# Decayed attention: the maxima's rows turned with the second diagonal step, copied across by ScalarE, and a lag of 9 score passes

**Trace summary.** How to read it: one execution, slowest core, us unless ns; L and a number is a source line. 1 busy time by engine, 2 the same in 40 slices (tenths; PEclk the granted TensorE clock), 3 DMA queues, 4 the chain that set the end, 5 groups by cost and what they waited for, 6 DMA issues and landing times. The chain is left out here.

```text
span 563.1 us, 10246 instructions; the slowest of 8 cores (553.4 to 563.1 us)
## 1 busy us (share of the span) xinstructions
PE 478.3 (85%) x3476; PEld 300.7 (53%) x3476; DVE 421.3 (75%) x910; ACT 373.7 (66%) x681; POOL 252.7 (45%) x444
## 2 busy tenths in 40 slices
PE   2806999999999999867899899899799687578997
PEld 2501433443344434345788575577657565467786
DVE  3699989989998995277787638577689799973432
ACT  3661888888888888845632557586468699974532
POOL 4277888777778677260000000014103698843200
PEclk9955999999999999999999999899988866857888
DMA  5057734743410003000000000000360000000000
GB/s 146 16 145 200 240 113 114 221 124 107 118 46 1 2 2 113 3 0 2 0 1 0 2 1 1 0 1 1 127 218 0 0 1 1 2 1 1 0 1 9
DMA packets 9732, 29.29 MB, mean 52 GB/s; under 512 B 2512, under 2 KB 3536, under 8 KB 9296
## 3 DMA queue, kind: packets, MB, share of 16 engines
q1 hardware_dynamic: 7948, 26.20, 15.2%
q10 hardware_dynamic: 1348, 1.90, 1.2%
q0 software_dynamic: 384, 0.53, 0.4%
HBM read 23.38 MB, written 5.24 MB: 51 GB/s over the span
## 5 line engine op out<-in xcount | busy, mean ns | idle before, releaser
L1201 ACT ACTIVATE attention_arena<-bank 128x512 f32<-128x512 f32 x256 | 140.6, 596 | 35.6 <-PE bank L1053 29.0
L1182 DVE CUSTOM_DVE_ANT_0 attention_arena<-bank,attention_arena 128x1024 f32<-128x1024 f32 x128 | 149.6, 1221 | 4.4 <-PE bank L1040 3.9
L965 POOL TENSOR_TENSOR attention_arena<-attention_arena 128x256 f32<-128x256 f32 x128 | 76.5, 613 | 22.7 <-DVE attention_arena L1182 21.5
L1119 PE MATMUL bank<-attention_arena 128*32 128x256 f32 x1024 | 81.6, 391 | 0.4 <-ACT attention_arena L1201 0.2
L2013 POOL TENSOR_TENSOR scaled_low<-ffn_tile,scaled_high 128x512 fp32r<-128x512 f32 x8 | 10.3, 1292 | 137.2 <-ACT scaled_high L2077 137.2
L2530 POOL TENSOR_TENSOR mixer_arena<-mixer_arena 128x1536 f32<-128x1536 f32 x15 | 51.5, 3440 | 5.0 <-ACT mixer_arena L2458 5.0
L115 PE MATMUL bank<-ident 128*128 128x128 f32 x340 | 46.7, 293 | 0.0
L115 PEld LDWEIGHTS bank<-ident 128*128 128x128 f32 x340 | 44.6, 208 | 3.8 <-issue 3.3
L1040 PE MATMUL bank<-attention_arena 64*128 64x512 bf16 x128 | 26.6, 416 | 18.9 <-DMA attention_arena<-k_parts 12.1
L1089 PE MATMUL bank<-attention_arena 51*128 51x256 bf16 x384 | 37.6, 274 | 2.8 <-ACT attention_arena L1201 1.3
L1119 PEld LDWEIGHTS bank<-attention_arena 128*32 128x32 f32 x1024 | 20.2, 108 | 34.7 <-ACT attention_arena L1201 23.8
(11 more groups left out here) (407 smaller groups left out, 1038.5 us busy)
## 6 DMA issues: line engine op xcount, KB each, us to landing
late<-exp_w SPq DMA_DIRECT2D x1, 4694.5 KB, 17.2
ffn_tile<-ffn_w SPq DMA_DIRECT2D x2, 1536.0 KB, 8.3
attention_arena<-q_parts SPq DMA_DIRECT2D x16, 96.0 KB
ffn_tile<-q_parts SPq DMA_DIRECT2D x16, 96.0 KB
attention_arena<-before_folded SPq DMA_DIRECT2D x8, 144.0 KB
attention_arena<-q_folded SPq DMA_DIRECT2D x7, 144.0 KB
attention_arena<-after_folded SPq DMA_DIRECT2D x7, 144.0 KB
att_tile<-att_w SPq DMA_DIRECT2D x1, 908.0 KB, 8.7
```

The costliest lines, as they stand in the source:

```text
L965: nc.gpsimd.tensor_tensor(own(k), own(k), t.rowmax[:, k % 32:k % 32 + 1].broadcast_to([P, 2 * P]), ALU.subtract).then_inc(z.lowered, 1)
L1119: mm = nc.tensor.matmul(pv[32 * h:32 * (h + 1), :], t.vstat[g % 2][:, j, h, :], t.probsT[:, b % PROBS, h // 2, h % 2, :], start=(s == 0), ...
L1182: nc.vector.tensor_tensor_reduce(weighted(k), score[k % 2][:, :], t.decay[:, start:start + T], 1.0, NEG, ALU.mult, ALU.max, t.rowmax[:, k ...
L1201: nc.scalar.activation(t.probsT[:, b % PROBS, e].rearrange("p q t -> p (q t)"), tiles[tile_of(b, e) % 3], ACT.Exp).then_inc(z.emptied, 1)
```

**Timings so far.**

| | us |
|---|---|
| median of 3 runs | 562.05 (561.65 to 566.13) |
| profiled execution | 564.93 |
| span of the profiled core (slowest of 8) | 563.1 |
| spans of all cores | 553.4 to 563.1 |
| from 80 to 100 us: TensorE, VectorE, ScalarE, GpSimd busy | 19.91, 18.65, 17.16, 17.77 of 20 |
| from 180 to 200 us: the same | 20.00, 17.82, 17.33, 13.75 of 20 |
| granted TensorE clock from 60 to 240 us | 1.00 |

**Task.**

```python
q = (x @ Wq.T + bq).reshape(B, T, H, hd)      # H = 16, hd = 8, T = 1024
k = (x @ Wk.T + bk).reshape(B, T, H, hd)
v = (x @ Wv.T + bv).reshape(B, T, H, hd)
scores = jnp.einsum('bqhd,bkhd->bhqk', q, k) * hd ** (-0.5)
lag = jnp.abs(idx[:, None] - idx[None, :])
scores = scores * jnp.exp(-alpha * lag)
attn = jax.nn.softmax(scores, axis=-1)        # exp(score - row maximum) / sum
out = jnp.einsum('bhqk,bkhd->bqhd', attn, v)
```

**Modification.**

- LAG is 9 passes instead of 10.
- TensorE turns the maxima's rows at the start of diagonal step 1 and not at the end of step 0, and both halves of step 1 are turned together ahead of the score pass.
- GpSimd makes the three parts in four steps instead of eight instructions and a sign change. The rows of ones in the keys become rows of minus ones.
- For the second place, ScalarE writes its three rows twice, and GpSimd copies three rows instead of six.
- VectorE casts its rows at the same residue of the pass number as before, which is now LAG + 2. GpSimd's unrelated `spreading_rows` moves from pass 3 to pass 5 of a chunk, its copy to the second place one pass earlier.

```diff
-TWO_ONES = float(np.array([0x3F803F80], np.uint32).view(np.float32)[0])
+TWO_MINUS_ONES = float(np.array([0xBF80BF80], np.uint32).view(np.float32)[0])
...
-    LAG, AHEAD, BEHIND = 10, 2, 2
+    LAG, AHEAD, BEHIND = 9, 2, 2
...
+    def other_side(c):
+
+        return t.qf[0:LINE, (c // 4) % 2, :, 1, (c % 4) * 2 * P:(c % 4 + 1) * 2 * P]
...
-                step(nc.gpsimd.tensor_scalar(t.negmax, t.rowmax[:, at:at + CHUNK], -1.0, None, ALU.mult))
-                maxima = t.negmax.rearrange("p (i e q) -> p e q i", i=2, e=2)
-                rest = t.rest8.rearrange("p (e q i) -> p e q i", e=2, q=2)
-                part = lambda e, a: t.lines[:, c % 2, :, :, KT * e + a]
-                for e in range(2):
-                    ins = nc.gpsimd.tensor_copy(part(e, 0), maxima[:, e])
-                step(ins)
...
+                maxima = t.rowmax[:, at:at + CHUNK].rearrange("p (i e q) -> p q i e", i=2, e=2)
+                rest = t.rest8.rearrange("p (q i e) -> p q i e", q=2, i=2)
+                part = lambda a: t.lines[:, c % 2, :, :, a::KT]
+                step(nc.gpsimd.tensor_copy(part(0), maxima))
+                step(nc.gpsimd.tensor_tensor(rest, maxima, part(0), ALU.subtract))
+                step(nc.gpsimd.tensor_copy(part(1), rest))
+                nc.gpsimd.tensor_tensor(part(2), rest, part(1), ALU.subtract).then_inc(z.lines_ready, 1)
...
-                    for e in range(2):
-                        rows = slice(KT * e, KT * e + LINE)
-                        nc.gpsimd.tensor_copy(t.qf[rows, (c // 4) % 2, :, 1, at:at + 2 * P],
-                                              t.qf[rows, (c // 4) % 2, :, 0, at - 2 * P:at]).then_inc(z.lines_spread, 1)
-                        pool.wait_ge(z.lines_spread, spread_before[c] + e + 1)
+                    rows = slice(KT, KT + LINE)
+                    nc.gpsimd.tensor_copy(t.qf[rows, (c // 4) % 2, :, 1, at:at + 2 * P],
+                                          t.qf[rows, (c // 4) % 2, :, 0, at - 2 * P:at]).then_inc(z.lines_spread, 1)
+                    pool.wait_ge(z.lines_spread, spread_before[c + 1])
...
-                    if k % CHUNK == 3:
+                    if k % CHUNK == 5:
                         spreading_rows(m, pool, k // CHUNK * (2 * DS // NCH), 2 * DS // NCH)
...
-                if k - LAG >= 0 and (k - LAG) % QB == 3:
+                if k - LAG >= 0 and (k - LAG) % QB == 2:
                     spread((k - LAG) // QB, k)
...
                 elif s == 1:
+                    turn_lines(c)
                     turn(b, 1, c, 0)
+                    turn(b, 1, c, 1)
                 else:
                     across(b, s, c)
-
-            def rest_of_weights(b):
-                c, s = divmod(b, QB)
-                if s == 0:
-                    turn_lines(c)
-                elif s == 1:
-                    turn(b, 1, c, 1)
...
-                if k >= LAG + 1 and (k - LAG - 1) % CHUNK == 0:
-                    put_lines((k - LAG - 1) // CHUNK)
+                if k >= LAG + 2 and (k - LAG - 2) % CHUNK == 0:
+                    put_lines((k - LAG - 2) // CHUNK)
...
                 act.wait_ge(z.filled, lines_tile(c) + 1)
+                if c % 4 in (1, 2):
+                    nc.scalar.activation(other_side(c), lines_source(c, 0), ACT.Copy)
                 nc.scalar.activation(lines_place(c, 0), lines_source(c, 0), ACT.Copy).then_inc(z.emptied, 1)
```

More of the change, by code:

```diff
@@ L571, in attention_tiles @@
     t.rowmax = take(32)
-    t.negmax, t.rest8 = take(8), take(8)
+    t.rest8 = take(8)
     t.bias = take(2)
@@ L689, in _ @@
         def _(pool):
-            nc.gpsimd.memset(t.kf0_pairs, TWO_ONES)
+            nc.gpsimd.memset(t.kf0_pairs, TWO_MINUS_ONES)
             nc.gpsimd.memset(t.vstat[0][:, :, :, :], 0.0)
@@ L867, in decayed_attention @@
     for c in range(NCH):
-        spread_before.append(spread_before[-1] + (2 if c % 4 in (1, 2) else 0))
+        spread_before.append(spread_before[-1] + (1 if c % 4 in (1, 2) else 0))
     def lines_place(c, e):
@@ L1005, in _ @@
                     pool.wait_ge(m.before_stored, 2 * BEFORE_STORED)
-                    nc.gpsimd.memset(t.kf1_pairs, TWO_ONES)
+                    nc.gpsimd.memset(t.kf1_pairs, TWO_MINUS_ONES)
                     nc.gpsimd.memset(t.vstat[1][:, :, :, :], 0.0).then_inc(z.v_ready, 1)
@@ L1132, in _ @@
                                      m.ident16[:, :].unsqueeze(1).broadcast_to([P, SUP // P, P]), start=True, stop=True)
-                if 0 <= k - LAG < UNITS:
-                    rest_of_weights(k - LAG)
                 if 0 <= k - LAG - BEHIND:
```

**Effect.** Run time went down by 1.3%.

The changed kernel took 554.82 us (median of 4 runs, 553.45 to 559.66) against 561.85 us before: the ratio is 0.987, with a 95% interval of 0.982 to 0.992. The prediction was 560.7 us, 558.0 to 563.0.

The account below looks back on a forecast made before the run. The prediction took ScalarE to bound the attention's across steps and TensorE's queue the diagonal. Its terms, -1.0 + 2.0 - 1.4 - 0.9 = -1.3 us, gave 560.7 us, with a range of 558.0 to 563.0.

Parts of the forecast that it names:

- What bounds: Attention: ScalarE bounds the across steps, twelve exponentials taking 6.78 us back to back; TensorE's unbroken queue bounds the diagonal.
- The joined transposes: Diagonal, eight single chunks: eight transposes in one go let the product end about 0.13 us earlier, -1.0 us in all.
- ScalarE's extra copies: Eight chunks with a second place: two row copies of 0.59 us start the across exponentials 0.25 us later, +2.0 us.
- GpSimd's copies off the path: One such chunk in four: the stall on GpSimd's two copies goes, as one remains and starts earlier, 4 x 0.35 = -1.4 us.
- The shorter lag: Start of the attention: little of the 1.15 us pass is gained, as the first transposes wait for GpSimd's lowering, -0.2 us.
- the earlier rows of the first chunk: First chunk: the rows are ready some 0.9 us earlier, for -0.7 us.

**Why the prediction was wrong.**

The forecast was 560.7 us, a gain of 1.3 us, and the kernel took 554.82 us, a gain of 7.0. The attention runs in 16 chunks, each with two diagonal steps (score columns turned by float32 transposes) and six across steps (scores computed anew); in eight chunks the rows of the maxima are needed in one place ("single" chunks), in eight in two. The main cause of the gain is that TensorE needs 0.29 us less for its work around the diagonal of a chunk (0.27 with two places), and that work bounds the chunk there. With TensorE's old order put back into the changed kernel, a single chunk took 11.12 us again instead of 10.83, one with two places 11.20 instead of 11.00, and the attention 189.3 us instead of 185.9: 3.4 of the attention's 5.2 us. With the new order alone in the kernel before, the attention fell from 191.1 to 188.45 us.

- **What bounds: right for the diagonal, not for the across steps.** The prediction said that ScalarE bounds the across steps and TensorE's unbroken queue the diagonal ones. The across part of a single chunk is 6.81 us before and after; the diagonal part went from 4.31 to 4.02 us, and the period with it. But ScalarE alone does not bound the across steps: in both kernels two exponentials of a pass start 0.49 us apart and the next pass's first one 0.65 us later, 1.14 us in all, where 0.49 twice would be 0.99. By their times the two engines wait for each other there: in the changed kernel the across product starts 0.05 us after the first exponential of the pass before it ends (109.69 after 109.64), and the next first exponential 0.09 us after that product ends. With three tile buffers the code makes them wait so; no run with more buffers was made.

- **The joined transposes, the step that failed, in size and in reach.** From busy times of 1.09 us for a group of eight transposes and 0.66 for each of two groups of four, the prediction took 0.13 us off the diagonal, and only in the eight single chunks: -1.0 us. Those busy times differ by 0.23 us, and what made 0.13 of it is not said. Measured was 0.29 us off the diagonal in single chunks and 0.27 in the others, which took 0.20 off their period, and nothing to speak of in the first and last chunk: 3.4 us in all. Starts of groups, not busy times, give it. The kernel before, in chunk 8:

```profile
146.81 0.40 PE L1063 MATMUL bank<-ident,attention_arena 128*128 128x128 bf16 x4
147.13 0.64 PE L1119 MATMUL bank<-attention_arena 128*32 128x256 f32 x8
147.70 0.66 PE L1053 MATMUL bank<-ident,attention_arena 128*128 128x128 f32 x4
148.29 0.39 PE L1040 MATMUL bank<-attention_arena 64*128 64x512 bf16 x2
148.61 0.66 PE L1053 MATMUL bank<-ident,attention_arena 128*128 128x128 f32 x4
149.20 0.64 PE L1119 MATMUL bank<-attention_arena 128*32 128x256 f32 x8
```

  The two groups of four took 0.59 us each from their start to the next group's, together 1.18; joined they took 0.98 (105.54 to 106.52): 0.20 us. The four small matmuls for the maxima's rows took 0.32 us between a score pass and a product (146.81 to 147.13), and 0.23 us right ahead of the transposes (105.31 to 105.54): 0.09 us. The second of these was not in the sum at all. The two are not quite apart: the other group of eight, with a product ahead of it, took 1.03 us (103.39 to 104.42), so some 0.05 of the 0.20 may belong to the neighbour.

- **ScalarE's extra copies: priced too high.** The prediction laid the copies of 0.59 us end to end with the exponentials and let the across exponentials of these chunks start 0.25 us later than before, +2.0 us in all. They started earlier. In chunk 5 of the changed kernel, one with two places, the first transposes began at 114.22 and the across exponentials at 118.76, 4.54 us later; in a single chunk it was 4.50 us, and before the change 4.79. The first copy came when it was forecast, 2.35 us after the first transposes; from there the prediction's chain of two copies, two exponentials and the save takes 2.7 us, and the measured one took 2.19. The engine starts an instruction before the one ahead of it has ended: copies and exponentials followed each other at 0.50 and 0.47 us while their own times are 0.59 and 0.57. The Trainium skill says the same of ScalarE ("ScalarE: Activation LUTs", section "What ACT_TABLE_LOAD costs": "Back-to-back ACTIVATEs overlap by ≈ 93 ns"); the 0.09 us between 0.59 and 0.50 agree with it. And in single chunks ScalarE waits 0.21 us for TensorE before its save, so a good part of a copy fills a wait. With the copies given back to GpSimd, the second of the two chunks with two places took 10.90 us instead of 11.00: a copy costs 0.10 us of its 0.59. With TensorE's old order it cost nothing: 11.20 us with the copy, and 11.20 in the kernel before without it.

- **GpSimd's copies off the path: right, and its size hangs on TensorE's order.** The prediction gave the end of TensorE's stall 1.4 us, 0.35 in each of four chunks. With TensorE's old order and the rest of the change in place such a chunk went from 11.49 us to 11.20, 0.29 us. With the new order and both copies given back to GpSimd, it took 11.51 us instead of 11.00 and TensorE waited 0.64 us. A faster TensorE alone, in the kernel before, left these chunks at 11.51 us. So the new order is worth nothing there until the copies are out of the way, and then 0.20 us; the single effects don't add up: undone one at a time, the order, the copies, the lag and GpSimd's four steps cost 3.4, 1.7, 0.8 and 0.6 us, 6.5 in all, where the whole is 5.2.

- **The shorter lag: the sum right, its parts wrong.** The prediction gave the lag 0.2 us, since GpSimd lowers the first chunk late, and 0.7 us to the earlier rows of the first chunk. Measured at the second chunk's first transposes, some 0.8 us were gained; with a lag of 10 put back they were 0.8 us later, and with GpSimd's nine instructions put back no later, so the gain is the lag's. TensorE need not wait for the last lowered block to start: in the changed kernel its first transposes start at 59.12 us, and the lowering ends at 59.65.

- **GpSimd's fewer instructions: left out of the sum after the first chunk.** With the nine put back, the fourth chunk took 11.62 us instead of 10.83, as GpSimd finished the maxima's rows late and TensorE waited 0.67 us for them. In the kernel before, with the same instructions and the longer lag, it took 11.13 us; that the shorter lag took the slack is argued, and was not tried by itself. In the code GpSimd clears the next group's buffers in that chunk.

- **Outside the attention: not foreseen.** The stretch from the last exponential to the first transposes behind the mixer's scan was 1.2 us shorter in the profiled execution, with the same code. The granted clock falls there to 0.50, the lower of the two levels (1.2 GHz), for some 4 us at a time, and the stretch follows where the first fall lands. In all eight cores after the change it came 10 to 20 us after the last exponential, where TensorE was not busy throughout (2.36 of 4.00 us in the fence below), and the stretch took 210.1 to 210.4 us. Before, it came there in one core (210.2 us), at 30 to 36 us in three (211.5 to 211.6) and at 126 to 132 us in three (211.3, 211.3 and, with a later spell at 0.81, 212.2); the eighth had only such a spell (210.9). In one core, followed step by step, the two executions differ by some 1.4 us in a single step: before, the gating matmuls took from 265.38 to 268.92 us, for the most part at 0.50, after, at 1.00, from 259.03 to 261.19. That core's windows around them, before:

```profile
258.20:266.20 8.00, 5.15 (x39) 4.00 (x39) 5.84 (x28) 4.95 (x13) 0.00 (x0) 0.95 0.01 2
266.20:268.20 2.00, 2.00 (x8) 0.51 (x4) 1.37 (x3) 0.31 (x1) 0.00 (x0) 0.50 0.01 4
```

and after, where the fall comes first and the window at 259.80 holds the same matmuls:

```profile
233.80:239.80 6.00, 4.04 (x20) 2.45 (x20) 3.71 (x8) 1.81 (x3) 5.77 (x4) 1.00 0.00 0
239.80:241.80 2.00, 1.45 (x5) 0.71 (x4) 1.73 (x2) 1.54 (x2) 2.00 (x2) 0.67 0.00 0
241.80:245.80 4.00, 2.36 (x12) 2.30 (x12) 3.50 (x13) 1.48 (x5) 1.09 (x1) 0.50 0.00 0
259.80:261.80 2.00, 2.00 (x10) 0.77 (x7) 1.42 (x3) 0.86 (x2) 0.00 (x0) 1.00 0.04 12
```

With only GpSimd's two copies put back into the changed kernel, two cores had the first fall early (210.2 and 210.3 us), five at 30 to 36 us and one at 126 us (211.2 to 211.5). With TensorE's old order put back, all eight had it early (210.0 to 210.3 us). So the 1.2 us come with the time at which the clock falls, not with less work nor, in that run, with the new order, and what moves that time was not tried. The stage behind it, 1.5 us shorter in the median, takes one of two values as well, 1.5 us apart: after, five cores had the shorter one and three the longer, before, one and seven. Attention and stretch make 6.4 of the 7.0 us; the rest lies within the interval of the ratio (0.5% of 560 us is 2.8 us) and stays open. The 7.0 us rest on four executions of each kernel. With one part undone at a time (ten executions each, 31 of the kernel before), the kernel took 557.65 to 558.81 us against 562.12, where undoing it cost the attention 0.6 to 3.4 us; so these times fit a gain of some 5 us as well as one of 7. Only the attention repeated: 185.9 us when the changed kernel was measured again. The range, 558.0 at its low end, was too narrow for the attention alone: 561.85 - 5.2 = 556.65.

**What to carry to other kernels.**

Where one engine's queue runs without a break, price a reordering by the distance from one group's start to the next group's, before and after, and look at every group whose neighbour changes: here a change of neighbour was worth about 0.09 us and a joined group 0.20 us, in nearly every chunk. A row of twelve instructions "back to back" can hide a small wait before every other one (1.14 us a pass, where ScalarE alone would need 0.99): look at the distance between single starts before saying which engine bounds. Price work added to a second engine only by what exceeds its waits, at its start-to-start distance (0.50 us, not 0.59); 0.59 us of copy cost 0.10. And where two things hold the same step (the matmul queue and GpSimd's copies in chunks 1 of four), shortening the one that does not bind gives nothing until the other is gone (11.49 to 11.51 us, but 11.20 to 11.00), so undo them together as well as one by one.

**What the runs showed of the hardware that was not expected.**

- Copies and exponentials of 0.57 to 0.60 us on ScalarE follow each other at 0.47 to 0.50 us. In the across steps only the second of a pair does (0.49 us); the next pair starts 0.65 us on, as its tile comes back from TensorE.
- All eight cores ran the attention at a granted clock of 1.00, with TensorE busy for 175.4 of 180 us (60 to 240 us, in the kernel before).
- The same code after the attention took 210.0 to 210.5 us where the granted clock fell to 0.50 10 to 20 us behind it and next only after 200 us, with no spell at 0.81 between, and 211.2 to 212.2 where it fell first at 30 to 36 or 126 to 132 us, over dense matmuls; cores of one execution differ in this. With GpSimd's nine instructions put back, one core had both an early fall and one at 32 us, and took 212.1.
- A core at a granted clock of 0.81 took 37.7 us for the experts, where one at 0.99 took 31.6:

```profile
525.40:563.10 37.70, 34.45 (x136) 29.01 (x134) 10.77 (x17) 12.74 (x31) 0.00 (x0) 0.81 0.01 4
```

The same stage after, on the same core:

```profile
522.60:554.20 31.60, 28.38 (x135) 24.77 (x134) 10.76 (x17) 12.73 (x31) 0.00 (x0) 0.99 0.01 5
```
